# First attention: residual added in PSUM by TensorE, output bias added to the rows earlier

**Profiler page.** One profiled execution on the slowest core, in us unless ns is written; L12 is line 12 of the kernel. 1 busy time (PEld: TensorE's weight loads), 2 busy tenths in 40 slices (PEclk: granted clock), 3 DMA queues, 4 the chain that ended last, 5 costly groups with the idle time before them and its releaser, 6 DMA issues.

```text
span 151.6 us, 4578 instructions; the slowest of 8 cores (151.0 to 151.6 us)
## 1 busy us (share of the span) xinstructions
PE 129.3 (85%) x1620; PEld 86.4 (57%) x1620; DVE 82.9 (55%) x218; ACT 83.9 (55%) x174; POOL 46.9 (31%) x79
## 2 busy tenths in 40 slices
PE   6996688967943989899998999998689999999980
PEld 5564554727621566465543344433348999999980
DVE  1568977782567916268684577731345632232263
ACT  3066699771465620544789696987039434444441
POOL 7250866359970076492222222220010000000000
PEclk9999999999786555999999999999999888888888
DMA  2670794041000020013279910000000000000001
GB/s 92 142 234 1 246 272 78 7 71 36 4 0 4 6 61 2 0 53 96 75 168 284 347 69 0 4 0 4 2 0 0 0 4 2 0 0 0 0 0 37
DMA packets 8847, 9.11 MB, mean 60 GB/s; under 512 B 4762, under 2 KB 7450, under 8 KB 8314
## 3 DMA queue, kind: packets, MB, share of 16 engines
q1 hardware_dynamic: 8682, 8.77, 20.8%
q10 hardware_dynamic: 144, 0.06, 0.1%
HBM read 7.85 MB, written 0.98 MB: 58 GB/s over the span
## 4 chain that ended last, share of the span: by engine, by line
PE 58%; ACT 14%; DVE 14%; issue 8%; DMA 2%; DVEq 1%; ACTq 0%
PE ps L971 11%; PE ps L986 10%; PE ps L818 5%; PE ps L803 5%; PE ps L776 5%; PE ps L588 3%; DMA early_sb<-early 2%; PE ps L862 2%; PE ps L551 2%; PE ps L725 2%; ACT probs L1199 2%; ACT ex L1101 2%; PE ps L840 2%; PE ps L686 2%; PE ps L701 1%
## 5 line engine op out<-in xcount | busy, mean ns | idle before, releaser
L1513 DVE TENSOR_REDUCE neg_max<-ps 128x2 f32<-128x1024 f32 x16 | 19.2, 1223 | 7.2 <-PE ps L776 7.1
L1226 ACT ACTIVATE Z<-ps,late_sb 128x256 f32<-128x256 f32 x32 | 13.4, 471 | 15.3 <-PE ps L971 15.2
L1199 ACT ACTIVATE probs<-ps 128x512 f32<-128x512 f32 x32 | 18.4, 596 | 3.8 <-PE ps L803 3.0
L986 PEld LDWEIGHTS ps<-w_sb,Z 128*128 128x128 f32 x128 | 18.1, 221 | 0.6
L986 PE MATMUL ps<-w_sb,Z 128*128 128x128 f32 x128 | 18.1, 306 | 0.0
L971 PE MATMUL ps<-M,w_sb 128*128 128x256 f32 x64 | 17.4, 424 | 0.0
L551 PE MATMUL ps<-idle 128*128 128x512 bf16 x46 | 15.9, 479 | 0.0
L1605 DVE SCALAR_TENSOR_TENSOR sq<-ps,weight,sq 128x128 f32<-128x128 f32 x16 | 5.6, 351 | 18.6 <-PE ps L986 18.6
L971 PEld LDWEIGHTS ps<-M,w_sb 128*128 128x128 f32 x64 | 13.1, 214 | 1.8
L803 PE MATMUL ps<-Qs,states 128*128 128x256 bf16 x64 | 11.8, 274 | 0.9 <-ACT Qs L1187 0.3
L818 PE MATMUL ps<-probs,Qblk 128*32 128x256 f32 x128 | 10.0, 389 | 0.0
(11 more groups left out here) (220 smaller groups left out, 242.1 us busy)
## 6 DMA issues: line engine op xcount, KB each, us to landing
w_sb<-w SPq DMA_DIRECT2D x4, 1024.0 KB, 11.2
states<-k_scratch SPq DMA_DIRECT2D x2, 288.0 KB
Z<-b SPq DMA_DIRECT2D x1, 512.0 KB, 13.8
k_scratch<-U SPq DMA_DIRECT2D x3, 128.0 KB
late_sb<-late SPq DMA_DIRECT2D x1, 347.0 KB, 6.0
Qs<-q_scratch SPq DMA_DIRECT2D x2, 144.0 KB
xT_sb<-xT SPq DMA_DIRECT2D x1, 256.0 KB, 3.5
x<-x_rows SPq DMA_DIRECT2D x1, 256.0 KB, 4.8
```

The costliest lines, as they stand in the source:

```text
L986: mm = nc.tensor.matmul(ps[:, down_banks(x)[q], 0:P], hidden[:, x % 2, f, q * P:(q + 1) * P], w2[:, x, f, :], start=f == 0, stop=f == FF_B ...
L1199: nc.scalar.activation(probs[:, g % 2, k, j:j + 2, :].rearrange("p j t -> p (j t)"), ps[:, TILE_BANKS[k % 2], :], ACT.Exp).then_inc(s_prob ...
L1226: nc.scalar.activation(hidden[:, x % 2, f, :], ps[:, bank, c:c + OWN], ACT.Gelu_apprx_tanh, bias=late[:, n:n + 1]).then_inc(s_gelu, 1)
L1513: nc.vector.tensor_reduce(neg_max[:, p % 2, j * NQ:(j + 1) * NQ], ps[:, 2 * (u % 2):2 * (u % 2) + 2, :], AX, ALU.max, negate=True).then_in ...
```

**Starting point.**

- measured time, three runs: 153.42 us median (152.95 to 153.47)
- time of the profiled execution; its span: 153.44 us; 151.6 us
- granted TensorE clock, mean by core: 0.878 to 0.903
- busy share: TensorE, VectorE, ScalarE, GpSimd: 85%, 55%, 55%, 31%
- GpSimd's bias add (L512): starts at 54.31, 1.27 us
- chain that ended last, by engine: TensorE 58%, ScalarE 14%, VectorE 14%, issue 8%

**Computes.**

```python
# first layer
measured = jnp.real(final).reshape(B, S, E)          # E = 128
attn = measured @ W_out.T + b_out
x = _layernorm(x + attn)                             # eps 1e-5
# second layer
h = x + attention(layer_norm(x, ln1_w, ln1_b), w_qkv, b_qkv, w_o, b_o)
x = _layernorm(x + h + moe_ff(layer_norm(h, ln2_w, ln2_b), ...))
```

**Change tried.** TensorE adds the residual: a matmul of the identity with `x0` writes each output bank first, and the output matmul accumulates on it. Residuals 0 and 1 stand ahead of the fold, residuals 2 and 3 behind it, where two warming matmuls stood. VectorE reads the statistics straight from PSUM; ScalarE copies the four blocks to `y0`, ahead of its logarithm. GpSimd adds the output bias to `x0` between its placings of states, during the entangling.

```diff
--- before.py
+++ after.py
@@ -487,6 +487,12 @@
                 nc.gpsimd.tensor_scalar(Qblk[r, QH - 1, q, :], U[1][other(r), 0, QH - 1, :], 1.0, None, ALU.mult).then_inc(s_top_block, 1)
                 pool.wait_ge(s_top_block, q + 1)
 
+            pool.wait_ge(d_late, 16)
+            pool.wait_ge(d_weights, 6 * 16)
+            nc.gpsimd.tensor_tensor(x0[:], x0[:], l("bias_out").unsqueeze(1).to_broadcast([P, NT, E]),
+                                    ALU.add).then_inc(s_x0b, 1)
+            pool.wait_ge(s_x0b, 1)
+
             for c in range(N_CHUNK):
                 pool.wait_ge(s_state, STEPS - N_CHUNK + c + 1)
                 r = slice(BLK * 3, BLK * 4)
@@ -508,10 +514,7 @@
 
             pool.wait_ge(s_sgn, 2 * len(AV_PIECES))
             nc.gpsimd.tensor_scalar(woutT[:], woutT[:], trig[:, A_PHASE2:A_PHASE2 + 1], None, ALU.mult).then_inc(s_wout, 1)
-            pool.wait_ge(d_weights, 6 * 16)
-            nc.gpsimd.tensor_tensor(x0[:], x0[:], l("bias_out").unsqueeze(1).to_broadcast([P, NT, E]),
-                                    ALU.add).then_inc(s_x0b, 1)
-            pool.wait_ge(s_x0b, 1)
+            pool.wait_ge(s_wout, 1)
             then(nc.gpsimd.memset(Ks[64:P].rearrange("p g j t -> p (g j t)").bitcast(U32), TWO_ONES))
             pool.wait_ge(s_xn, NT)
             then(nc.gpsimd.memset(Qs[64:P].rearrange("p g j t -> p (g j t)").bitcast(U32), 0))
@@ -716,6 +719,15 @@
 
             pe.wait_ge(s_sgn, NT)
             warm(WARM[4], FOLD_BANKS[0])
+            def residual(q):
+
+                nc.tensor.matmul(ps[:, OUT_BANKS[q], 0:E], ident[:], x0[:, q, :], start=True, stop=False)
+
+            pe.wait_ge(d_weights, 6 * 16)
+            pe.wait_ge(s_x0b, 1)
+            pe.wait_ge(s_sgn, 2 * NT - 2)
+            residual(0)
+            residual(1)
             pe.wait_ge(s_fold, 1)
             pe.wait_ge(s_sgn, 2 * NT)
             for k in range(FOLD_COLS):
@@ -726,14 +738,15 @@
                                               sgn[r, part * FOLD_COLS + k].rearrange("p g n -> p (g n)"),
                                               start=k == 0, stop=k == FOLD_COLS - 1)
             mm.then_inc(s_cols_ps, 1)
-            pe.wait_ge(d_weights, 6 * 16)
-            warm(WARM[5], 0)
+            residual(2)
+            residual(3)
             pe.wait_ge(s_cols_dve, 1)
             pe.wait_ge(s_wout, 1)
             for q in range(NT):
                 if q == NQ:
                     pe.wait_ge(s_cols, 1)
-                nc.tensor.matmul(ps[:, OUT_BANKS[q], 0:E], measTT[:, q, :], woutT[:], start=True, stop=True).then_inc(s_out_ps, 1)
+                nc.tensor.matmul(ps[:, OUT_BANKS[q], 0:E], measTT[:, q, :], woutT[:], start=False,
+                                 stop=True).then_inc(s_out_ps, 1)
             warm(WARM[6], 4)
 
 
@@ -1138,6 +1151,9 @@
                 nc.scalar.activation(to, to, ACT.Exp, scale=-0.5).then_inc(done, 1)
 
 
+            for q in range(NT):
+                act.wait_ge(s_stats, q + 1)
+                nc.scalar.activation(y0[:, q, :], ps[:, OUT_BANKS[q], 0:E], ACT.Copy).then_inc(s_y0, 1)
             act.wait_ge(s_var1, 1)
             inverse_root(rstd2[:], moments[:, :, 1], 1, eps_sq[:], 1 + LN_EPS, s_rstd2)
             inverse_root(rstd[:], moments[:, :, 1], 2, eps[:], 1.0, s_rstd1)
@@ -1448,31 +1464,21 @@
 
             dve.wait_ge(s_cols_ps, 1)
             nc.vector.tensor_copy(measTT[:, 0:NQ], ps[:, FOLD_BANKS[0]:FOLD_BANKS[NQ], 0:P]).then_inc(s_cols_dve, 1)
-            dve.wait_ge(s_x0b, 1)
-
-            def residual(q):
+
+            def statistics(q):
                 dve.wait_ge(s_out_ps, q + 1)
-                nc.vector.tensor_tensor(y0[:, q, :], ps[:, OUT_BANKS[q], 0:E], x0[:, q, :], ALU.add).then_inc(s_y0, 1)
-
-            def statistics(q):
-                dve.wait_ge(s_y0, q + 1)
-                nc.vector.bn_stats(stats[:, q, :], y0[:, q, :]).then_inc(s_stats, 1)
+                nc.vector.bn_stats(stats[:, q, :], ps[:, OUT_BANKS[q], 0:E]).then_inc(s_stats, 1)
 
             def moments_of(q):
                 dve.wait_ge(s_stats, q + 1)
                 return nc.vector.bn_aggr(moments[:, q, :], stats[:, q, :])
 
-            residual(0)
-            residual(1)
             for q in range(NT):
                 statistics(q)
-                if q + 2 < NT:
-                    residual(q + 2)
-                elif q:
-                    moments_of(q - 2)
-            for q in range(NT - 2, NT):
-                ins = moments_of(q)
-            ins.then_inc(s_var1, 1)
+                if q:
+                    moments_of(q - 1)
+            moments_of(NT - 1).then_inc(s_var1, 1)
+            dve.wait_ge(s_y0, NT)
             dve.wait_ge(s_rstd2, 1)
             for q in range(NT):
                 nc.vector.tensor_scalar(xn[:, q, :], y0[:, q, :], moments[:, q, 0:1], rstd2[:, q:q + 1], ALU.subtract,
```

**Predicted.** Around the change the kernel was taken as one serial chain with TensorE at the low clock. A 0.35 us gain and 0.3 us loss sum to nearly nothing; leaning a little lower gave 153.2 us, range 152.4 to 153.8.

**Effect.** Faster: a run takes 0.8% less time than it did.

The changed kernel takes 152.07 us (median of 8 runs, 151.86 to 152.34) where the kernel before takes 153.26 us beside it: a ratio of 0.992, interval 0.9898 to 0.9941 (ratios here and below leave out executions in a second, slower state of the chip). The profiled execution took 151.95 us, its slowest core spanning 150.1 us.

What follows compares the result with a forecast made beforehand.

Steps and rivals of the forecast that it cites:

- The likeliest case: Whole kernel: -0.35 and +0.3 us sum to nearly nothing, 153.2 us; chance of staying within 0.5% 0.72.
- the early clock: TensorE's 0.70 us gap ahead of the fold, filled, could raise the clock before the output matmuls: up to 1.0 us back.
- The delay of the fold: Ahead of the fold: residuals 0 and 1, behind warming ending at 53.02, end near 53.98, costing about 0.3 us.
- The saving behind the output matmuls: After the last output matmul: VectorE's residual add leaves the chain, statistics start 0.49 us sooner; net gain 0.35 us.
- the 0.15 us set aside for the short aggregate and the copies: Ahead of ScalarE's logarithm: one short aggregate and ScalarE's copies give back about 0.15 us of the 0.49 us.
- The bias add: GpSimd, before its last placing of states: 1.27 us fits 2.78 us idle, nothing on the chain waited; cost zero.
- Residuals 2 and 3 in place of two warming matmuls: Behind the fold: they take the slot of two warming matmuls of the same column passes, about 1.0 us; cost nothing.
- The strongest case against: Fold's small tiles drain, fold starts 0.7 us late, copies delay the logarithm 0.3 us more, clock rises later: 154.3 us.

**Why the prediction was wrong, and where it was right.**

The larger part of the gain of 1.2 us (153.26 to 152.07 us) is TensorE's clock; the arithmetic taken off VectorE is the smaller part. The residual matmuls of blocks 0 and 1 fill the 0.7 us in which TensorE stood still ahead of the fold. The granted clock then rises from 1.2 to 2.4 GHz between 53.4 and 56.1 us on the eight cores instead of between 57.1 and 60.3, and the four output matmuls, which lie on the chain, take 1.13 us in place of 2.04 on the slowest core. Two runs that differ in nothing but two warming matmuls at this place show it. The changed kernel without its front residuals ran at 0.9962 of the time before (152.99 us), and with two warming matmuls in their stead at 0.9906 (152.21 us), 0.86 us less by the ratios. The shorter VectorE part brings 0.58 us by itself (0.37 to 0.80), and it has a second use: it keeps TensorE's next idle time short. The two add to 1.44 us; the ratio of the whole change, 0.992, lies inside the interval of the run with both (0.9889 to 0.9924).

**The likeliest case was mispicked.** The forecast was 153.2 us, from 0.35 us saved and 0.3 us lost, with the early clock told as "possible, not likely" and priced at up to 1.0 us. This is the step that failed: a term of up to 1.0 us entered the sum as almost nothing. The mechanism was the one named and the price was close, 0.91 us on the slowest core. It came on every profiled core, in each run that filled the idle time. The profile before held a hint that was not read: its eight cores had rise times from 57.07 to 60.26 us, and the core at 57.07, core 5, had output matmuls of 1.13 us:

```profile
57.38 1.13 PE L736 MATMUL ps<-woutT_sb,measTT 128*128 128x128 f32 x8
```

```profile
57.00:58.00 1.00, 1.00 (x7) 0.65 (x6) 0.18 (x2) 0.08 (x1) 1.00 (x1) 0.96 0.00 0
```

The clock's return was thus near the output matmuls already, and a few microseconds more or less would matter. The prediction rested on the clock of a single core. The range, 152.4 to 153.8 us, also left no room for this case: by the forecast's own terms, 0.35 and 1.0 us saved and 0.3 us lost, it comes to 152.4 us, the very low end.

**The delay of the fold was mis-sized.** It was priced at about 0.3 us, from matmuls of 0.47 to 0.51 us at the low clock behind warming that ended at 53.02. The two residuals took 0.86 us on the chain (53.04 to 53.89), 0.43 us each, and the fold started 0.10 us later than before (53.82 against 53.72). With this alone the sum would have been 0.2 us lower.

**The saving behind the output matmuls was right at the low clock and interacts with the high one.** It was put at 0.35 us. At the low clock, the time from the last output matmul to the logarithm fell from 1.25 to 0.79 us, by 0.46 us; the 0.15 us set aside for the short aggregate and the copies was mostly not needed. At the high clock the old chain of adds and statistics could not keep up with the output matmuls and needed 1.57 us, the new one 0.88 us: 0.69 us. The copies on ScalarE end at 59.20 and the logarithm starts at 59.22, but VectorE's last aggregate ends at 59.12, 0.10 us ahead of it, the same distance as before. So the copies cost next to nothing.

**The bias add cost nothing, as forecast.** Moved alone it ran at 0.9997 (0.9986 to 1.0009), 153.46 us.

**Residuals 2 and 3 in place of two warming matmuls cost nothing only at the high clock.** The forecast put them at nothing with the clock low. In the run without the front residuals, where the clock was low at this place, they took 1.22 us where the warming matmuls had taken 1.03, and the output matmuls started 3.76 us after the fold instead of 3.59, 0.17 us later. In the whole change the clock had risen, they took 0.71 us (56.34 to 57.06), and the output matmuls started 3.39 us after the fold.

The strongest case against, a later rise of the clock and 154.3 us, did not come about.

**What the prediction did not see at all** is that the early clock can be lost again. With five warming matmuls in place of three ahead of the fold and nothing else changed, the clock rose early on all cores, yet the kernel took 153.93 us (ratio 1.0015). TensorE finished its fill behind the output matmuls sooner and stood still for 1.26 us ahead of the transposes, and on two of eight cores the clock fell to 0.50 again around 64 to 66. With three more warming matmuls in that place the idle time was 0.60 us, there was no second fall, and the kernel took 152.80 us (0.9923). In turn, the changed kernel with three warming matmuls fewer there stood still for 1.21 us, fell on five of eight cores, and took 153.38 us (0.9993). So the whole change keeps its gain because both idle times are short: nothing in place of 0.70 us ahead of the fold, and 0.57 us ahead of the transposes, where filling alone left 1.26.

The Trainium skill, page "TensorE: Matmul & The Clock Gate", section "What's actually happening", says that a gate sets the array's clock by how busy TensorE has recently been, at one of two rates. Around the change the traces agree: the granted clock there is 0.50 or 1.00, and a mixed value such as 0.58 is a one-us slice of the table in which it switched. In the last part of the same traces they do not: from about 119 us on most cores are granted 0.81, which is neither of the two. The section "HAM oscillation — how this bites in real kernels" of the same page of the Trainium skill describes a kernel whose TensorE waits about 3 to 5 us for transfers, drops back to the low rate in each wait and starts the next burst cold. Much shorter waits were enough here: with 1.21 to 1.26 us of idle time ahead of the transposes some cores fell, and with 0.56 to 0.61 us none did.

What stays open: why only some cores fall after the same idle time. Over the four kernels that had it, 24 profiled cores stood still for 1.21 to 1.26 us ahead of the transposes, and seven fell. All seven had seen the clock rise between 54.4 and 56.5 us. None fell of the six on which it rose before 54.0 us, nor of the eight on which it rose at 57.0 us or later; those eight are three cores of the kernel before and five of the one with the bias add moved alone. Three others, on which it rose at 54.0 to 55.3 us, did not fall either. So the idle time alone does not decide; the falls go with the time of the rise as well, and why was not tested. The fall was traced in one execution of each kernel only; that it made the slowest cores of the other executions slow is borne out by their times (153.93 and 153.38 us with the long idle time, 152.80 and 152.07 with the short one), not by their traces.

**What to carry to other kernels.**

When serial work runs at the low clock, look at TensorE's idle times ahead of it before counting instructions: a matmul that fills one can be worth more than it costs, and useful work does as well as warming. After any change that makes TensorE faster, size the fills again, since they end sooner while the other engines take as long as before, and the idle time behind them grows. Read the clock windows of all cores, not of one, as their spread tells how near a stage is to the other level.

**What the runs showed of the hardware that was not expected.**

- An early clock and a lost clock came from the same edit. In the kernel before, two extra warming matmuls ahead of the fold, alone, made the clock rise about 4 us earlier and left the time as it was (ratio 1.0015, 0.9997 to 1.0033).
- The second fall comes late: in the changed kernel with the long idle time, TensorE stood still from 58.94 to 60.15 on core 0, and the clock fell at about 62.1, some 2 us after the idle time had ended, and stayed low for 3.4 us. The cost was 1.6 us.
- Matmuls that replace warming can cost time at one clock and none at the other: the two residuals behind the fold delayed the output matmuls by 0.17 us at the low clock only.
- Statistics read from PSUM take what they took from SBUF, 0.28 us for 128x128, and ScalarE's four copies from PSUM are 0.26 us apart.
